# Per-tile normalisation, a mixed input for the receptance and one merged value product in the tail of a fused macaron block

**Profile.** How to read it: one execution, slowest core, us unless ns; L and a number is a source line. 1 busy time by engine, 2 the same in 40 slices (tenths; PEclk the granted TensorE clock), 3 DMA queues, 4 the chain that set the end, 5 groups by cost and what they waited for, 6 DMA issues and landing times.

```text
span 104.7 us, 2056 instructions; the slowest of 8 cores (103.5 to 104.7 us)
## 1 busy us (share of the span) xinstructions
PE 97.5 (93%) x743; PEld 91.7 (88%) x743; DVE 70.8 (68%) x255; ACT 64.9 (62%) x138; POOL 8.2 (8%) x21
## 2 busy tenths in 40 slices
PE   6999699999999999989998999999998999998890
PEld 6988499999999999779997999999998998986780
DVE  5535696764696289737773879976899784754752
ACT  4546737645665465648756788877777445868640
POOL 1000000018000000009910000000000000000000
PEclk9999999999999999999999999999999999999999
DMA  2999999990000000000000000038100000000001
GB/s 65 151 282 293 300 333 325 316 314 27 0 9 0 0 0 0 0 0 6 0 0 0 0 0 9 3 91 212 48 0 0 6 0 0 0 0 6 0 0 50
DMA packets 2473, 7.46 MB, mean 71 GB/s; under 512 B 280, under 2 KB 800, under 8 KB 2336
## 3 DMA queue, kind: packets, MB, share of 16 engines
q1 hardware_dynamic: 2464, 7.33, 24.2%
HBM read 7.19 MB, written 0.14 MB: 70 GB/s over the span
## 4 chain that ended last, share of the span: by engine, by line
PE 73%; DVE 12%; ACT 8%; issue 4%; DVEq 0%; ACTq 0%
PE y L944 14%; PE z L879 7%; PE z L881 6%; PE z L880 6%; PE y L871 4%; PE z L887 3%; PE y L866 3%; ACT hidden L378 2%; PE z L866 2%; PE y L1003 2%; PE y L1034 2%; PE SF L974 1%; PE y L879 1%; PE SA L902 1%; PE z L1092 1%
## 5 line engine op out<-in xcount | busy, mean ns | idle before, releaser
L378 ACT ACTIVATE hidden<-z,early_params 128x256 f32<-128x256 f32 x72 | 30.0, 470 | 16.7 <-PE z L881 15.7
L879 PE MATMUL z<-xT_hi,w_hi 128*128 128x256 f32 x64 | 19.3, 301 | 1.0 <-ACT hidden L378 1.0
L880 PE MATMUL z<-xT_lo,w_hi 128*128 128x256 f32 x64 | 17.9, 280 | 0.0
L881 PE MATMUL z<-xT_hi,w_lo 128*128 128x256 f32 x64 | 17.9, 280 | 0.0
L944 PE MATMUL y<-w_raw,hidden 128*128 128x128 f32 x144 | 17.5, 276 | 0.0
L944 PEld LDWEIGHTS y<-w_raw,hidden 128*128 128x128 f32 x144 | 16.7, 192 | 0.1
L879 PEld LDWEIGHTS z<-xT_hi,w_hi 128*128 128x128 f32 x64 | 12.1, 189 | 1.5 <-ACT hidden L378 1.4
L880 PEld LDWEIGHTS z<-xT_lo,w_hi 128*128 128x128 f32 x64 | 12.1, 189 | 0.1
L881 PEld LDWEIGHTS z<-xT_hi,w_lo 128*128 128x128 f32 x64 | 12.0, 188 | 0.0
L672 DVE TENSOR_TENSOR h_lo<-hidden,h_hi 128x512 fp32r<-128x512 f32 x14 | 9.6, 689 | 1.4 <-ACT h_hi L410 1.2
L612 DVE SCALAR_TENSOR_TENSOR x_res<-y,half_gates,x_res 128x128 f32<-128x128 f32 x18 | 5.5, 346 | 6.8 <-PE y L944 6.8
(11 more groups left out here) (238 smaller groups left out, 185.5 us busy)
## 6 DMA issues: line engine op xcount, KB each, us to landing
w_raw<-w SPq DMA_DIRECT2D x8, 512.0 KB, 11.0
side_params<-side SPq DMA_DIRECT2D x1, 1221.0 KB, 16.6
w_raw<-w SPq DMA_DIRECT2D x2, 256.0 KB, 5.4
w_bc<-w_rows SPq DMA_DIRECT2D x1, 512.0 KB, 5.8
w_bc<-w_rows SPq DMA_DIRECT2D x1, 384.0 KB, 6.3
early_params<-early SPq DMA_DIRECT2D x1, 171.0 KB, 2.8
x_res<-x SPq DMA_DIRECT2D x1, 128.0 KB, 2.3
out<-x_res SPq DMA_DIRECT2D x2, 64.0 KB, 1.6
```

Source lines behind the costliest of these rows:

```text
L378: last = act.activation(h_of(q, i + n2), z[j % Z_BANKS][:, n2 * TOK:(n2 + 1) * TOK], ACT.Silu, bias=bias1(q, i + n2))
L879: pe.matmul(dst, hi, m_hi, start=start, stop=False)
L880: pe.matmul(dst, hi, m_lo, start=False, stop=False)
L881: return pe.matmul(dst, lo, m_hi, start=False, stop=stop)
```

**Starting point.**

- time, median of 3 runs: 108.47 us (106.87, 108.47, 117.58)
- time of the profiled execution: 106.86 us
- its span, slowest core: 104.7 us (cores 103.5 to 104.7)
- granted TensorE clock: 1.000 (core 6: 0.999)
- busy, share of the span: PE 93%, weight loads 88%, VectorE 68%, ScalarE 62%, GpSimd 8%
- chain that ended last, by engine: PE 73%, VectorE 12%, ScalarE 8%, issue 4%
- table loads on ScalarE: 1283 ns each
- second mixture's last products end: 84.16 us into the span
- channel mixing 0, first transpose: 86.21 us
- splats, first transpose: 91.88 us
- channel mixing 1, first transpose: 98.73 us

**Reference program.**

```python
x = x + 0.5 * mixture_of_experts(ln(x))       # 8 experts, top 2, and a shared one, 128 -> 512 -> 128
x = x + state_space(ln(x))
x = x + 0.5 * mixture_of_experts(ln(x))
x = x + 0.5 * channel_mixing(ln(x))           # o = 0
x = x + splats(ln(x))
x = x + 0.5 * channel_mixing(ln(x))           # o = 1

def channel_mixing(x):
    x_prev = x shifted by one token
    xr = mu_r * x + (1 - mu_r) * x_prev
    xk = mu_k * x + (1 - mu_k) * x_prev
    r = sigmoid(xr @ W_r.T)
    k = xk @ W_k.T
    return r * (relu(k) ** 2 @ W_v.T)

def splats(x):
    d2 = max(|x|^2 + |p|^2 - 2 x @ p.T, 0)    # 64 splat positions p
    gauss = amplitude * exp(-0.5 * d2 / scale^2)
    attn = gauss @ gauss.T, rows divided by their sum (+ 1e-8)
    return attn @ (x @ Wv) @ Wo
```

**Change tried.** The change touches the end of the second mixture and the tail, and two small setup instructions.

- Channel mixing: the key product stays as two products per tile (the current and the shifted input, with weights scaled by mu_k). The receptance had two products per tile as well. Now ScalarE makes mu_r * x, VectorE adds (1 - mu_r) * x_prev, and TensorE does one product per tile on that mixed input. Both receptances stand ahead of the values on TensorE.
- Normalisation in the tail: square root, reciprocal and scaling go by tile, with a semaphore count for each tile, and statistics of tile 0 are issued between the residual additions.
- End of the second mixture: the products of tile 0 come first, then those of tile 1 with the transposes of the accumulator behind their first; the order of the residual additions follows. In the last expert's first half only tile 0 is now multiplied; all four products of tile 1 come in its second half.
- Splats: the product with Wv Wo shares the moving operand with the one with the splat positions (192 columns), and the additive term |p|^2 is put down ahead of the transposes. One transpose per tile instead of two; VectorE squares the copied tile where ScalarE squared the second transpose. Banks are dealt out anew.
- The fill products go from 18, 18, 18 ahead of the three transposes to 9, 11, 12.
- Setup: one more ScalarE copy (128x128) at the end of the first mixture, one more memset, and two fewer scalings on GpSimd.

```diff
         prod = sb("prod", [P, 4, P])
+        l_moving = sb("l_moving", [P, S + P])
+        l_first = sb("l_first", [P, S + P])
...
 
-        mix = {(m, n): sb(f"mix_{m}{n}", [P, P]) for m in "kr" for n in range(2)}
+        mix = [sb(f"mix_k{n}", [P, P]) for n in range(2)]
         one_minus = sb("one_minus", [P, 2])
         xT_pad = sb("xT_pad", [P, TOK + 1])
...
-        p_sq, p_scaled, x2_scaled, inv_rows = (sb(n, [P, S]) for n in ("p_sq", "p_scaled", "x2_scaled", "inv_rows"))
-        p2_scaled = sb("p2_scaled", [P, S])
+        p_sq, x2_scaled, inv_rows = (sb(n, [P, S]) for n in ("p_sq", "x2_scaled", "inv_rows"))
+        p_scaled, p2_scaled = l_moving[:, 0:S], l_first[:, 0:S]
         amp2 = sb("amp2", [S, 1])
         l_xT, l_sq = h_of(1, 0), h_of(1, 1)
...
         a_conv, a_dt = (z[1], y[2]), (z[2], SA)
-        l_dist, l_V, l_ET, l_out = (z[1], y[0]), (z[2], SF), (z[0], SA), (y[1], y[2])
+        l_dist, l_ET, l_out, l_sum = (y[0], y[1]), (z[0], SA), (z[1], y[2]), z[2]
...
                 pool.wait_ge(pool_setup, 1)
-                for n, m in enumerate("kr"):
-                    w = sp_(f"w{m}T")
-                    pool.tensor_scalar(mix[m, 0][:, :], w, sp_("mu_" + m), None, ALU.mult)
-                    pool.tensor_scalar(mix[m, 1][:, :], w, one_minus[:, n:n + 1], None, ALU.mult)
+                pool.tensor_scalar(mix[0][:, :], sp_("wkT"), sp_("mu_k"), None, ALU.mult)
+                pool.tensor_scalar(mix[1][:, :], sp_("wkT"), one_minus[:, 0:1], None, ALU.mult)
                 pool.wait_ge(inv_made, 1)
-                pool.tensor_tensor(p_scaled[:, :], sp_("pT"), inv_rows[:, :], ALU.mult)
+                pool.tensor_tensor(p_scaled, sp_("pT"), inv_rows[:, :], ALU.mult)
...
...
 
             def deviation_then_tables(n, tables):
                 deviation(n)
+                act.preload_act_table_set(tables)
+
+            def deviation_by_tile(n, t):
+
+                act.wait_ge(ln_stats, TILES * n + t + 1)
+                act.activation(sd[:, t:t + 1], mv[:, t, 1:2], ACT.Sqrt, bias=eps_col[:, :]).then_inc(tail_sd, 1)
+
+            def tail_deviations(n, tables):
+                act.preload_act_table_set(SQRT)
+                for t in range(TILES):
+                    deviation_by_tile(n, t)
                 act.preload_act_table_set(tables)
...
+                        act.activation(l_moving[:, S:S + P], tile(SF, 3), ACT.Copy).then_inc(l_moving_made, 1)
...
             def channel_mixing(o):
 
                 for t in range(TILES):
+                    act.wait_ge(r_xT, TILES * o + t + 1)
+                    act.activation(tile(r_mu, t), xT_pad[:, t * P + 1:(t + 1) * P + 1], ACT.Copy, scale=sp_("mu_r"))\
+                        .then_inc(r_mu_made, 1)
+                for t in range(TILES):
                     act.wait_ge(r_k_mm, TILES * o + t + 1)
...
-                for t in range(TILES):
-                    act.wait_ge(ln_T, TILES * LN_L + t + 1)
-                    act.activation(tile(l_sq, t), xh_T_act[t][:, 0:P], ACT.Square).then_inc(l_sq_made, 1)
...
-            act.preload_act_table_set(SQRT)
-            deviation_then_tables(LN_R[0], EXP_TANH)
+            tail_deviations(LN_R[0], EXP_TANH)
             channel_mixing(0)
-            act.preload_act_table_set(SQRT)
-            deviation_then_tables(LN_L, EXP_TANH)
+            tail_deviations(LN_L, EXP_TANH)
             splats()
-            act.preload_act_table_set(SQRT)
-            deviation_then_tables(LN_R[1], EXP_TANH)
+            tail_deviations(LN_R[1], EXP_TANH)
...
                 dve.reciprocal(rstd[:, :], sd[:, :]).then_inc(ln_rstd, 1)
                 dve.wait_ge(ln_rstd, n + 1)
+
+            def tile_statistics(n, t):
+                dve.wait_ge(x_done, TILES * (n - 1) + t + 1)
+                dve.bn_stats(stat[:, t, :], tile(x, t)).then_inc(ln_bn, 1)
+
+            def tile_moments(n, t):
+                dve.wait_ge(ln_bn, TILES * n + t + 1)
+                dve.bn_aggr(mv[:, t, :], stat[:, t, :]).then_inc(ln_stats, 1)
+
+            def tile_rstd(n, t):
+                dve.wait_ge(tail_sd, TILES * (n - TAIL) + t + 1)
+                dve.reciprocal(rstd[:, t:t + 1], sd[:, t:t + 1]).then_inc(tail_rstd, 1)
+
+            def tile_normed(n, t):
+                dve.wait_ge(ln_stats, TILES * n + t + 1)
+                dve.wait_ge(tail_rstd, TILES * (n - TAIL) + t + 1)
+                dve.tensor_scalar(tile(xh, t), tile(x, t), mv[:, t, 0:1], rstd[:, t:t + 1], ALU.subtract, ALU.mult)\
+                    .then_inc(ln_xh, 1)
+
+            def tail_normed(n):
+
+                tile_rstd(n, 0)
+                tile_normed(n, 0)
+                tile_rstd(n, 1)
+                tile_normed(n, 1)
 
             def norm(n):
                 statistics(n)
...
 
+                n = LN_R[0]
                 for t in range(TILES):
                     dve.wait_ge(x_biased, t + 1)
                 last(0).then_inc(x_summed, 1)
-                others(1).then_inc(x_summed, 1)
                 dve.wait_ge(x_summed, 1)
                 others(0).then_inc(x_done, 1)
+                others(1).then_inc(x_summed, 1)
+                tile_statistics(n, 0)
                 dve.wait_ge(x_summed, 2)
                 last(1).then_inc(x_done, 1)
+                tile_moments(n, 0)
+                tile_statistics(n, 1)
+                tile_moments(n, 1)
+                tail_normed(n)
...
 
             def channel_mixing(o):
-                norm(LN_R[o])
-                for t in range(TILES):
-                    dve.wait_ge(ln_T, TILES * LN_R[o] + t + 1)
-                    dve.tensor_copy(xT_pad[:, t * P + 1:(t + 1) * P + 1], xh_T[t][:, 0:P]).then_inc(r_xT, 1)
-                for t in range(TILES):
-                    dve.wait_ge(r_relu_made, TILES * o + t + 1)
-                    dve.tensor_tensor(tile(r_sq, t), tile(r_relu, t), tile(r_relu, t), ALU.mult).then_inc(r_sq_made, 1)
-                for t in range(TILES):
+
+                def gated(t):
                     dve.wait_ge(r_gate_made, TILES * o + t + 1)
                     dve.wait_ge(r_v_mm, TILES * o + t + 1)
                     dve.scalar_tensor_tensor(tile(r_t, t), tile(r_gate, t), 1.0, r_v[t][:, 0:P], ALU.add, ALU.mult)\
                         .then_inc(r_sum, 1)
+
+                def summed(t):
                     dve.wait_ge(r_sum, TILES * o + t + 1)
                     dve.scalar_tensor_tensor(tile(x, t), tile(r_t, t), 0.25, tile(x, t), ALU.mult, ALU.add)\
                         .then_inc(x_done, 1)
 
+                for t in range(TILES):
+                    dve.wait_ge(ln_T, TILES * LN_R[o] + t + 1)
+                    dve.tensor_copy(xT_pad[:, t * P + 1:(t + 1) * P + 1], xh_T[t][:, 0:P]).then_inc(r_xT, 1)
+                for t in range(TILES):
+                    dve.wait_ge(r_mu_made, TILES * o + t + 1)
+                    dve.scalar_tensor_tensor(tile(r_mixed, t), xT_pad[:, t * P:(t + 1) * P], one_minus[:, 1:2],
+                                             tile(r_mu, t), ALU.mult, ALU.add).then_inc(r_mixed_made, 1)
+                for t in range(TILES):
+                    dve.wait_ge(r_relu_made, TILES * o + t + 1)
+                    dve.tensor_tensor(tile(r_sq, t), tile(r_relu, t), tile(r_relu, t), ALU.mult).then_inc(r_sq_made, 1)
+                gated(0)
+                summed(0)
+                gated(1)
+                if o == 0:
+                    tile_statistics(LN_L, 0)
+                summed(1)
+                if o == 0:
+                    tile_moments(LN_L, 0)
+                    tile_statistics(LN_L, 1)
+                    tile_moments(LN_L, 1)
+                    tail_normed(LN_L)
+
             def splats():
-                norm(LN_L)
                 for t in range(TILES):
                     dve.wait_ge(ln_T, TILES * LN_L + t + 1)
                     dve.tensor_copy(tile(l_xT, t), xh_T_dve[t][:, 0:P]).then_inc(l_xT_made, 1)
+                    dve.wait_ge(l_xT_made, t + 1)
+                    dve.tensor_tensor(tile(l_sq, t), tile(l_xT, t), tile(l_xT, t), ALU.mult).then_inc(l_sq_made, 1)
 
                 for t, b in enumerate(l_dist):
                     dve.wait_ge(l_dt_mm, t + 1)
                     dve.tensor_scalar(l_dt[:, t * S:(t + 1) * S], b[:, 0:S], 0.0, None, ALU.min).then_inc(l_dt_made, 1)
-                for t in range(TILES):
-                    dve.wait_ge(l_v_mm, t + 1)
-                    dve.tensor_copy(l_v[:, t, 0:P], l_V[t][:, 0:P]).then_inc(l_v_made, 1)
+                    dve.tensor_copy(l_v[:, t, 0:P], b[:, S:S + P]).then_inc(l_v_made, 1)
                 dve.wait_ge(l_B_mm, 1)
-                dve.tensor_copy(l_B[0:S, :], y[0][0:S, 0:P + 1]).then_inc(l_B_made, 1)
+                dve.tensor_copy(l_B[0:S, :], l_sum[0:S, 0:P + 1]).then_inc(l_B_made, 1)
                 for t in range(TILES):
                     dve.wait_ge(l_out_mm, t + 1)
                     dve.reciprocal(rden[:, t:t + 1], l_out[t][:, P:P + 1]).then_inc(l_rec, 1)
```

(96 more changed lines are left out.)

**Predicted.** The prediction took the tail to be bound by dependences; 0.35 + 0.55 + 0.05 + 0.3 = 1.25 us takes the profiled 106.86 to 105.6. As the median lay higher, at 108.47, it forecast 105.9 us, range 104.7 to 107.8.

**Outcome.** The kernel now needs 0.87% less time.

The changed kernel takes 106.28 us (median of 20 runs, lowest 105.73), the kernel before 107.31 us (20 runs, lowest 106.74). The ratio is 0.9913, with a 95% interval of 0.9888 to 0.9938: 0.9% faster, 0.93 us of 107.31, between 0.67 and 1.20. Runs in which a group of cores ran at a lower clock are left out of the ratio, not of the medians.

What follows compares the result with a forecast made beforehand.

Steps and rivals of the forecast that it cites:

- sum of 1.25 us: Whole tail: 0.35 + 0.55 + 0.05 + 0.3 us saved of the 104.7 us span.
- The end of the second mixture: Before mixing 0: root and reciprocal of tile 0 run under tile 1's statistics, its normalised tile some 0.35 us earlier.
- the last addition to x start as before: End of the second mixture: TensorE has the same products, so this addition still starts near 84.29.
- Channel mixing 0 and the seam behind it: Second receptance halved and moved ahead: second value about 0.3 us earlier, last tanh about 0.65; 0.55 us for stage and seam.
- The last tanh was to come 0.65 us earlier: Channel mixing 0: the last tanh, which released the table load at 89.66, comes about 0.65 us earlier.
- this was to count in full: Channel mixing 0: the tanh's 0.65 us counts in full, as it released the table load whose end released the root.
- the mixing on ScalarE and VectorE was to fit in while TensorE does the keys: Channel mixing 0: the mixing's 0.28 and 0.29 us steps fit in while TensorE does the keys.
- The splats: VectorE's squares, 0.29 us each in series, keep the sum product 2.8 us behind the transposes: nothing, give or take 0.15.
- the seam behind them: Normalisation between the splats and channel mixing 1: gives 0.05 us.
- Channel mixing 1: The value that started at 101.62 comes 0.3 us earlier, and the end with it.
- and with it the end: Channel mixing 1: the value's 0.3 us gain reaches the end of the kernel.
- The feared way to a slower kernel: Tail: less filling idles TensorE, its clock is halved, mixing products take twice as long, 108.0 us; slower by over 2%: 0.04.

**Why the prediction was right.**

The prediction took the tail for a chain of waits, which only a shorter chain speeds up, and that is what the runs show. The tail is channel mixing 0, the splats and channel mixing 1; a seam is the normalisation between two of them. From the last expert's first product to the end of the last sum it took 20.77 us before and 19.98 after, 0.79 us less (median of eight cores), and the whole kernel is 0.67 to 1.20 us faster by its interval. The forecast of 105.9 us lies 0.4 us below the measured 106.28. Its sum of 1.25 us was above the 0.79 us that the tail shows: 0.23 us of the difference lies in channel mixing 0 and 0.18 in channel mixing 1. That the time came nearer than the sum is luck: 0.3 us were added to the sum's 105.6 because three runs of the kernel before had a median of 108.47 us, and the median of twenty was 107.31. From that median the sum gives 106.06, while 105.9 lies 2.4% below the 108.47 that it was set against.

**The main cause** is two things that each bring the root and the transpose behind it forward, and that bring more together. One is that square root, reciprocal and scaling are taken by tile. The other is that the receptance (the gate of a channel mixing) takes one product per tile where it took two, and comes ahead of both values, which lets ScalarE finish its last tanh and load the root's table sooner. With one root for both tiles and the rest of the change kept, the tail took 20.53 us, 0.55 more than with the whole change and 0.24 less than before it. With the receptance put back alone it took 20.70 us, or about 20.5 (an estimate) without a pause of VectorE that only this run had, so about 0.27 less than before. The two alone make about 0.5 of the 0.79 us; the rest needs both, and most of it lies in mixing 0, as told below.

**The end of the second mixture** was forecast to give 0.35 us and gave 0.32. The reason held: the root of tile 0 runs while VectorE still makes the statistics of tile 1. From the last expert's first product to the first transpose it took 4.22 us before and 3.90 after. With one root for both tiles it took 4.29 us, so the root by tile gives 0.39; the other 0.07 (4.29 against 4.22) is lost. The prediction had the last addition to x start as before, but with the new order of products and additions it starts 2.43 us behind the last expert's first product, where it was 2.33. That the fill products (whose result nobody reads) in front of the transpose were cut is not the cause: that cut alone, in the kernel before, left the stretch at 4.21 us.

**Channel mixing 0 and the seam behind it**, from its first transpose to that of the splats, was forecast at 0.55 us and gave 0.32 (5.67 us before, 5.35 after). The mechanism was right for the kernel before: the last tanh releases a table load of 1.28 us, and its end releases the next root. With the old receptance put back the roots still start at the load's end, 0.5 us after the first moments are there, and the stretch takes 5.76 us. With the new receptance and one root for both tiles it takes 5.50. So the root by tile alone costs 0.09 us here and the receptance alone gives 0.17, while both give 0.32.

Two steps were off. The last tanh was to come 0.65 us earlier behind the transpose and came 0.43 earlier. And this was to count in full: but the load now ends at 90.97 (core 1) and the moments of tile 0, which the root also needs, at 90.99, so an earlier tanh alone would bring next to nothing more, and of the 0.43 us 0.32 reach the transpose.

The step behind both is that the mixing on ScalarE and VectorE was to fit in while TensorE does the keys. In mixing 0 it does not. The second root delays the load for exp and tanh, which ends 1.05 us behind the first transpose where it was 0.66 (0.67 with one root for both tiles, where the mixing waits for no load); the product `mu_r * x`, which ScalarE makes for the receptance's mixed input, stands behind it on ScalarE's queue, and with it the mix, the receptances and the squares are late. VectorE's first product with the gate starts 3.02 us behind the transpose, where it was 2.77. With `mu_r * x` left out it started at 2.80 us, the load for the root started 0.72 us earlier than before behind the transpose (2.73 against 3.45), and the stretch took 5.13 us and not 5.35, so 0.22 of the missing 0.23 us is this product behind its wait; in mixing 1, where the product waits only 0.10 us for the load, leaving it out gave 0.03.

The product itself needs no exp or tanh: the Trainium skill, "ScalarE: Activation LUTs", section "Table sets: the hidden batching unit", has copy and relu in every set. By that rule only its place in the queue makes it wait. The trace shows the wait, as it starts 0.02 us behind the load and its input was there 0.39 us earlier for tile 0 (87.06 + 0.29 against 87.74); no run here puts the product ahead of the load, so the reason is not shown.

**The splats** were forecast to give nothing, give or take 0.15 us, and the seam behind them 0.05; together they gave 0.01 (6.85 us before, 6.84 after). TensorE lost four products and two transposes, but VectorE now copies and squares both tiles in turn, and the second tile's transpose comes 0.53 us behind the first. The product that sums over the tokens starts 2.87 us behind the first transpose, 2.82 before. The seam did give its share: from that product to the next transpose it was 4.03 us before and 3.97 after. So both steps held, and the one took what the other gave.

**Channel mixing 1** was forecast at 0.3 us and gave 0.12 (4.01 us before, 3.89 after). The last value (the product of the squares with W_v for tile 1) does start 0.32 us earlier. What failed is the step "and with it the end". The value now starts behind a wait instead of behind a running product and takes 0.49 us where it took 0.39, so it is ready only 0.22 us earlier. And VectorE has two gated products and two sums to do in the last microsecond. The first of them starts no earlier than before (2.75 us behind the transpose, before 2.72), and the one for the last value starts at 102.14, behind the sum of tile 0, though by the 0.11 us that it follows a value elsewhere it could have started at 102.02 (an estimate). With these two swapped the gated product came 0.12 us earlier and the end only 0.03, as the sum that was put back then stands ahead of the last one. So the longer value and VectorE's own four steps together hold the end, and no order of the four that was tried frees it.

**The feared way to a slower kernel**, a lower TensorE clock behind less filling, did not occur. TensorE waited 0.52, 0.24 and 0.80 us ahead of the three first transposes, and the granted clock stayed between 0.998 and 1.000 on the cores.

**What to carry to other kernels.**

When ScalarE changes tables at each seam, look for which ends last ahead of the root, the load or the statistics. Where the statistics of both tiles end last, and those of tile 0 are issued before tile 1 is summed, splitting the root by tile paid 0.39 us (4.29 against 3.90 us at the end of the second mixture); behind the splats, where the statistics of both tiles stand ahead of the first root, the stretch fell by 0.05 (6.89 against 6.84). Where the load ended last it paid nothing: with the old receptance the stretch took 5.76 us with roots by tile and 5.67 with one root in the kernel before. A root in two pieces also moves the load that follows it, so any work newly given to ScalarE behind that load has to be priced from the load's end; at mixing 0 this left 0.15 us of the gain (5.50 against 5.35). A saving on the second to last engine of a chain counts only as far as the last engine's own work leaves room; and where cores start the tail up to 1.9 us apart, compare stretches and not spans.

**What was not expected of the hardware.**

- A pause without a cause in the profile: VectorE's wait was over at 100.81 and its instruction started at 101.22, in the kernel with the old receptance put back. The chain of each of its eight cores has the same 0.40 us (the last stretch was 4.20 or 4.21 us on each), and in the tail of no other kernel here was one over 0.2 us. What causes it stays open. It made this tail about 0.2 us longer (20.70 us against the estimate of 20.5), as much as some of the gains that are compared here, so a variant's chain should be looked through for such a pause before its time is put down to its edit.
- A change of tables costs its load and hardly more here: in the kernel before the load starts 0.02 us behind the tanh that ends at 89.64 and the root starts at 90.95, so the gap is 1.31 us. The Trainium skill, "ScalarE: Activation LUTs", section "What ACT_TABLE_LOAD costs", gives 1283 ns for the load, which agrees, and 2.66 us for a whole switch with a drain, which this trace does not show; the measurement decides.
- Two 128x128 fp32 product passes took 0.39 us behind a running product and 0.49 us behind a wait, with their weight loads at 0.30 us in both.
